# Moving the last projection's weight chunks, its first left factor and sum, and spacing out the weights' sums

### What does this kernel compute?

```python
h = einsum('bct,bcd->bdt', x, cond_w[condition])            # mixes the 64 tokens of a batch
q, k, v = h @ Wq.T, h @ Wk.T, h @ Wv.T                       # 32 query heads, 8 key/value heads of 128
q, k = rmsnorm(q, q_norm_w), rmsnorm(k, k_norm_w)
attn = softmax(q @ k.T / sqrt(128) + alibi_and_causal_mask)  # over the 64 positions of a batch
x = x + (attn @ v) @ Wo.T                                    # the output projection, inner size 4096
y = x @ weight.T + bias + scale * (x @ A[adapter].T) @ B[adapter].T
z = y @ W_base.T + b_base + 0.5 * sum_over_experts(irfft-like map of (y @ enc.T) @ (coefs * mask).T)
x = x + z
```

### What does the change do?

1. Chunks of the last projection of each block (pair 3) are prepared no earlier than 6 quarters ahead of the step that uses them (`LAST_LEAD`).
2. For pair 3 the sum s3 is made at quarter -12 of its unit in place of -9, and the first left factor at -19 in place of -7.6.
3. The four sums of a round, each a VectorE addition of 128x1024, stood at one place in the order (quarter 8 of the round); they now stand 1.5 quarters apart, at 7.7, 9.2, 10.7 and 12.2, and the stores at 14.2 in place of 11.5. In setup the rounds' loads, additions and stores get other places too, two additions at a time.

```diff
 LEFT_AT = (dict(s3=-9, s2=-3, s1=2.6, s4=6.6, op=(-8, -6, -2, 4.4, 8.4, 12.4, 16.4)),
-           dict(s3=-9, s2=3.4, s1=4.6, s4=7.6, op=(-7.6, -3.6, -0.4, 4.4, 8.4, 12.4, 16.4)))
+           dict(s3=-12, s2=3.4, s1=4.6, s4=7.6, op=(-19, -3.6, -0.4, 4.4, 8.4, 12.4, 16.4)))
+LAST_LEAD = 6
...
         self.add("weff_lo", 1, 2)
+        self.sums_load(*ROUNDS[0])
         self.product(3, 0)
...
         for n in range(KT):
-            if n in (0, 4, 6):
-                self.sums_load(*ROUNDS[(0, 4, 6).index(n)])
-            if n in (2, 5, 7):
-                self.sums_add(*ROUNDS[(2, 5, 7).index(n)])
+            if n in (1, 2):
+                self.sums_add(*ROUNDS[0], (("t1", "t2"), ("t3", "t4"))[n - 1])
             if n == 3:
                 self.sums_store(*ROUNDS[0])
+            if n == 4:
+                self.sums_load(*ROUNDS[1])
+            if n in (5, 7):
+                self.sums_add(*ROUNDS[n // 2 - 1], ("t1", "t2"))
...
             if n in (5, 7):
-                self.sums_store(*ROUNDS[(n - 3) // 2])
+                self.sums_add(*ROUNDS[n // 2 - 1], ("t3", "t4"))
+            if n == 6:
+                self.sums_load(*ROUNDS[2])
             self.product(n, 1)
+            if n in (5, 7):
+                self.sums_store(*ROUNDS[n // 2 - 1])
...
             if n >= SLOTS:
                 last = max(free[n - SLOTS] + AT["w_hi"], last + 1.8)
+                u, c = self.chunks[n]
+                kind, blk, number = self.units[u]
+                if kind == "o" and number == KV_HEADS // 2 - 1:
+
+                    last = max(last, QUARTERS * (self.first_step[self.units[u]] + c // 2) + c % 2 - LAST_LEAD)
...
             self.at(start, 0, lambda pair=pair, c=c: self.sums_load(pair, c))
-            self.at(start, 8, lambda pair=pair, c=c: self.sums_add(pair, c))
-            self.at(start, 11.5, lambda pair=pair, c=c: self.sums_store(pair, c))
+            for i, stage in enumerate(("t1", "t2", "t3", "t4")):
+                self.at(start, 7.7 + 1.5 * i, lambda pair=pair, c=c, stage=stage: self.sums_add(pair, c, [stage]))
+            self.at(start, 14.2, lambda pair=pair, c=c: self.sums_store(pair, c))
```

More of the change, by code:

```diff
@@ L453, in sums_load, with sums_add @@
             self.add(f"t_load{i}", pair, c)
-    def sums_add(self, pair, c):
-        for stage in ("t1", "t2", "t3", "t4"):
+    def sums_add(self, pair, c, stages):
+        for stage in stages:
             self.add(stage, pair, c)
```

### What does the profiler show before the change?

The page is one execution under the profiler, slowest core; times in us unless marked ns, Lnnn a source line. Parts: engine busy times, 40 slices in busy tenths (PEclk is TensorE's granted clock), DMA queues, the critical chain, the costliest instruction groups (busy, mean ns, idle before and its releaser), DMA issues.

```text
span 2430.0 us, 32932 instructions
## 1 busy us (share of the span) xinstructions
PE 2391.8 (98%) x11706; PEld 1984.4 (82%) x11706; DVE 1719.3 (71%) x2766; ACT 1325.4 (55%) x3273; POOL 243.6 (10%) x272
## 2 busy tenths in 40 slices
PE   9999999999999999999999999999999999999998
PEld 6887888788788888888788888888788888888877
DVE  5767868686846777777845777777864686868682
ACT  3245656475625656566724656565743565657560
POOL 0101010001111101010011101010010101010111
PEclk9999999999999999999999999999999999999999
DMA  6774434432532242424343242423254242423250
GB/s 226 277 279 152 167 130 144 151 121 71 208 119 98 81 139 79 144 81 131 131 141 130 70 156 70 156 70 122 87 176 139 70 146 80 139 87 132 70 198 35
DMA packets 88439, 316.15 MB, mean 130 GB/s; under 512 B 12717, under 2 KB 13229, under 8 KB 87125
## 3 DMA queue, kind: packets, MB, share of 16 engines
q1 hardware_dynamic: 70292, 247.14, 29.7%
q10 hardware_dynamic: 10944, 37.54, 4.2%
q0 software_dynamic: 7040, 29.36, 3.3%
HBM read 282.54 MB, written 31.46 MB: 129 GB/s over the span
## 4 chain that ended last, share of the span: by engine, by line
PE 90%; DVE 6%; issue 1%; ACT 1%; DMA 1%; ACTq 0%; POOL 0%; DVEq 0%; POOLq 0%
PE main L982 75%; PE pv_bank L1176 3%; PE qt_bank L1141 3%; PE s_bank L1157 2%; PE s_bank L1158 2%; DVE ring L1455 1%; PE pt_bank L1165 1%; PE pt_bank L982 1%; PE s_bank L982 1%; PE qt_bank L982 1%; DVE qn L1520 1%; DVE lefts L1455 0%; DMA sums<-in_wo 0%; DVE acc L1458 0%; ACT ring L1187 0%
## 5 line engine op out<-in xcount | busy, mean ns | idle before, releaser
L982 PE MATMUL main<-ring,act_hi 128*128 128x512 f32 x3584 | 1150.9, 402 | 0.0
L982 PEld LDWEIGHTS main<-ring,act_hi 128*128 128x128 f32 x3584 | 642.7, 189 | 111.2
L982 PE MATMUL main<-ring,act_lo 128*128 128x512 f32 x1792 | 703.3, 392 | 0.0
L982 PE MATMUL main<-ring,lefts 128*128 128x512 f32 x2688 | 625.2, 391 | 0.0
L1455 DVE TENSOR_TENSOR ring<-raw,ring 128x1024 fp32r<-128x1024 f32 x448 | 549.4, 1229 | 69.7 <-ACT ring L1187 67.8
L982 PEld LDWEIGHTS main<-ring,lefts 128*128 128x128 f32 x2688 | 501.4, 188 | 102.6
L1187 ACT ACTIVATE ring<-raw 128x1024 fp32r<-128x1024 f32 x448 | 472.0, 1057 | 200.8 <-PE main L982 200.7
L982 PEld LDWEIGHTS main<-ring,act_lo 128*128 128x128 f32 x1792 | 337.5, 188 | 74.8
L1776 POOL TENSOR_TENSOR rstd<-mean,half 128x4 f32<-128x4 f32 (+1 forms) x192 | 173.5, 904 | 1635.6 <-DVE mean L1565 1635.6
L1341 ACT ACTIVATE prob<-score,peak 128x64 f32<-128x64 f32 x512 | 136.8, 338 | 179.6 <-DVE peak L1620 179.6
L1313 ACT ACTIVATE sq<-main 128x128 f32<-128x128 f32 x640 | 168.1, 276 | 70.8 <-PE main L982 68.5
(11 more groups left out here) (143 smaller groups left out, 2360.3 us busy)
## 6 DMA issues: line engine op xcount, KB each, us to landing
raw<-in_wq SPq DMA_DIRECT2D x128, 512.0 KB, 4.2
raw<-t_scratch SPq DMA_DIRECT2D x128, 512.0 KB, 3.2
raw<-in_wo SPq DMA_DIRECT2D x96, 512.0 KB, 3.2
raw<-in_wkv SPq DMA_DIRECT2D x64, 512.0 KB, 4.1
sums<-in_wo ACTq DMA_DIRECT2D x32, 512.0 KB, 7.4
t_scratch<-sums ACTq DMA_DIRECT2D x32, 512.0 KB, 4.2
raw<-f_scratch SPq DMA_DIRECT2D x32, 512.0 KB, 4.7
acc<-in_x POOLq DMA_DIRECT2D x16, 512.0 KB, 3.5
```

The costliest lines, as they stand in the source:

```text
L982: mm = eng.matmul(bank, a, b, start=start and n == 0 and m == 0, stop=stop and n == len(terms) - 1 and m == 2, skip_group_check=further)
```

### How long did it take before?

| what | value |
|---|---|
| median of three runs | 2429.62 us |
| the profiled execution, its span | 2431.79 us, 2430.0 us |
| TensorE matmul busy | 2391.8 us (98%) |
| VectorE busy, ScalarE busy | 1719.3 us (71%), 1325.4 us (55%) |
| TensorE busy in 180-210, 210-240, 240-270 us | 27.12, 28.19, 29.35 us of 30 |
| TensorE busy in 330-360, 450-480 us | 27.66, 27.67 us of 30 |
| granted clock in 180-240, 330-360, 450-480 us | 0.94; 1.00 in 240-270 us and in nearly all else |
| TensorE busy in 600-630, 1170-1200, 1740-1770, 2310-2340 us | 27.53, 27.58, 27.53, 27.57 us of 30 |
| VectorE busy in the same four | 28.23, 29.42, 29.49, 29.60 us of 30 |
| VectorE busy in 630-660, 660-690 us | 27.08, 13.77 us of 30 |

### What happened to the run time?

About level: a run takes 0.44% less time than it did.

The changed kernel takes 2418.65 us (median of six runs, 2416.89 to 2420.94) against 2430.39 us for the kernel before, timed beside it (2426.94 to 2431.65): a ratio of 0.9956, 95% interval 0.9946 to 0.9967. It is faster by 11.7 us by the medians and by 10.7 us by the ratio; 20.6 us were forecast. The time lies in the forecast range, near its slow end; the gain is about half of the forecast one.

What follows compares the result with a forecast made beforehand. The prediction took TensorE, busy 98% of the span, to bound the kernel. From 2429.6 us it took 13 us for the rounds of sums and 8 us for the last projections, giving about 2409 us, between 2401 and 2420.

Steps and rivals of the forecast that it cites:

- What bounds the kernel: Whole kernel: TensorE, busy 98% of the span, bounds it; only its idle stretches and their clock cost can be won back.
- Main cause of the gain: First block's rounds of sums: four VectorE additions of 1.22 us in a row leave TensorE idle 2.34 us, plus 1.8 us clock.
- The three rounds that follow each other: Among the first block's five stretches: 10.0 us idle and 7.2 us clock, together 17 us; three quarters counted, 13 us.
- The last projection: Ahead of each block's last projection: some 4 us of work leaves, against a 1.75 us wait; 8 us counted in all.
- Setup: In setup: the new places were counted as nothing.
- The sum: Whole kernel: 2429.6 - 13 - 8, about 2409 us.
- The strongest way to the other side: Last projection: held-back chunks make it wait at several steps, some 8 us per block, about 2441 us; slower: 0.04.

### Why was the prediction right on the sums in a row and wrong on the last projection and the stores?

- **What bounds the kernel.** The prediction said that TensorE, 98% busy, sets the time and that only its idle stretches and the clock around them can be won. That held: TensorE is busy 99% of the shorter span, and of the 14.2 us by which it is shorter, 7.1 us is idle time and 7.1 us busy time for the same matmuls.
- **Main cause of the gain.** It was said that four VectorE additions in a row hold up the low part of the probabilities, on which TensorE waits, and that spacing them wins back the stall and the clock lost behind it. This is right and it is the largest part of the outcome: at the two rounds that stand by themselves TensorE's idle time fell from 2.34 and 2.33 us to 0.11 and 0.12, and the granted clock there rose from 0.94 to 1.00, which is 4.4 + 3.6 = 8.0 us in that profile. With the rounds' parts alone put into the kernel before it took 2423.43 us in place of 2428.72 (ratio 0.9977, interval 0.9968 to 0.9986).
- **The three rounds that follow each other.** The forecast's sum counted three quarters of 17 us, 13 us, for all five rounds of sums in the first block, and took the stores to cost no more than before. This step failed too: they cost more, because the change also moves them 2.7 quarters (groups of six matmuls) later. Their issuing then holds ScalarE for 2.67 us where TensorE needs it, a stall of 2.69 us, and the next round's loads wait on ScalarE for 4.99 us for the stores to land, a stall of 1.41 us. Moving the stores alone, in the kernel before, made it 6.2 us slower (2434.92 us), with 2.8 us more idle time in 144 to 186 us. In the changed kernel 144 to 262 us has 7.26 us of idle time where it had 5.64; only the clock, 0.96 to 1.00 over 76 us, 3 us, was won there. Even that is not firm: in two other kernels with the same rounds the clock in 144 to 186 us was 0.96 and 0.92 in place of 1.00, which is 1.7 and 3.4 us. The five rounds of the blocks brought 9.4 us in the profile, not 13, and with them alone the median fell by 5.3 us.
- **The last projection.** The step that failed here is that the moves take some 4 us of VectorE's work out of the stretch ahead of it, against a wait of 1.75 us, for 8 us over four blocks. The moved factor and sum do leave the stretch. But holding the weight chunks back until 6 quarters ahead of their use only moves their parts from its middle to its end, ahead of the last tile's low probabilities: the wait of 1.75 us for the scaled queries became one of 1.5 us for these. The two parts alone made the kernel 2.7 us faster (2426.03 us, ratio 0.9990, 0.9981 to 0.9999), and idle time over the four stretches fell by 2.4 us. Without the hold-back, the rest kept, it fell by 7.6 us, to 4.3, close to the 8 us forecast; the kernel took 2415.12 us (ratio 0.9944 to the kernel before, where the whole change has 0.9956; the intervals overlap). With the hold-back kept and one left factor of 1.22 us moved behind the last low part, the idle time was 5.0 us and the time 2414.70 us.
- **Setup** was counted as nothing. In 60 to 144 us TensorE was idle for 1.3 us in the kernel before and for 0.5 to 0.7 us in three other profiles of the same setup, and never with the new order, which so wins 0.5 to 1.3 us. It was not run by itself.
- **The sum.** By the profiles it is 8.0 + 1.4 + 2.4 + 1 = 12.8 us, where the forecast's sum was 21 us: 5.6 us less from the last projection, 3.6 less from the rounds, 1 more from setup. The spans differ by 1.4 us more; that lies in the first 60 us, where these kernels differ among each other without a pattern (TensorE idle for 5.1 to 6.9 us, clock 0.89 to 0.94). The times show 11.7 us (interval 8 to 13 us). The block rounds alone (5.3 us) and the last projection alone (2.7 us) make 8.0 us of that. No run shows where the other 3.7 us come from: setup is in it, and the three intervals together leave about 4 us either way, by my estimate.
- **The strongest way to the other side** was that chunks held back arrive late and the last projection waits for its weights at each step, for about 2441 us. It did not come. The profile of the kernel after has no wait of TensorE for chunk parts in that projection. The hold-back did harm, but ahead of the projection and not in it.

### What carries over to other kernels?

Where an engine is 95% busy through a stretch, taking an operation off the wait that shows only helps if it leaves the stretch; look for the next operation on which the bottleneck waits, and count what will stand in the queue ahead of that one. Filler work, such as splitting weights, should be ready early enough to fill the engine's own waits and not be held until the queue is longest. And a DMA issued from a computing engine has two places to watch: it waits in that engine's order for its source, and the next DMA into the same buffer waits there for it to land, so a round's stores need to lie behind their data and well ahead of the next loads. How long a store takes to land depends on the place too: here it was 4.0 us at one place and 7.1 us a few us later.

### What did the runs show of the hardware?

The clock lost behind a stall is not the same in each execution. Behind the stall of 2.34 us that ends at 345.45 us in the kernel before, six matmuls took 2.24 us in place of 1.38. Its windows there (stretch; its length, TensorE busy and instructions; granted clock, DMA share, GB/s):

```profile
346.00:348.00 2.00, 2.00 (x8) 0.65 0.00 0
348.00:350.00 2.00, 2.00 (x8) 0.50 0.00 0
350.00:352.00 2.00, 2.00 (x11) 1.00 0.84 340
```

So the clock fell to the lower of its two levels, 1.2 of 2.4 GHz, after the stall, and came back while TensorE was busy all the time. The Trainium skill, page "TensorE: Matmul & The Clock Gate", section "Part 1: The HAM clock gate (the "warmup" mystery)", says that the throttled state is the default and that activity releases it; the trace agrees, with the 0.50 and the 1.00 of these rows.

The same stall near 473 to 479 us left a granted clock of 0.96 over 450 to 495 us in the kernel before and with the stores later alone, and 1.00 with the last projection's parts alone (the 0.98 of the table above ends at 480 us, ahead of the rest of that loss). The stall of 2.6 to 3.1 us near 176 to 180 us left 1.00, 1.00, 0.93, 0.93 and 0.86 over 172 to 196 us in the five kernels that have it. The stalls of 1.5 to 1.75 us ahead of the last projection left 1.00 over 30 us in every kernel. For a forecast this means that a clock term read from one execution can be missing in the next one.

The stores were not quick to issue either: two of them held ScalarE's queue for 2.67 us, against 0.33 and 0.44 us for the two ahead of them. And in the two profiles in which no weight load was issued just ahead of them they landed in 4.0 and 3.2 us (median), but in 6.8 to 7.1 us in the five in which two loads of the same size went first.
